# One product for the last bias, last scores by chunk, and four small moves in an eight-core graph-attention kernel

## The chip, the cores and the metric

The kernel runs as one program on the 8 cores of one Trainium2 chip. Each core takes 8 of the 64 batches and never speaks to another core. The metric is the device time of the slowest core, in microseconds (us).

## The reference

For each batch, 128 rows of 384 numbers are normalised and rectified; two graph-attention layers follow, and their result is added to the input. With h the rows and the weights already per layer:

```
h = relu(layernorm(x))
for each of 2 layers:
    u_left, u_right = h (W_left h)^T / sqrt(384), h (W_right h)^T / sqrt(384)
    u = u_left on and above the diagonal, u_right below it, where adj is set
    e = exp(u) * adj ;  attention = e / (row sum of e + 1e-10)
    ctx = attention @ (h W_lin^T + b_lin)
    h = relu((ctx - mean) / (std + 1e-3) * a + b)
out = x + h
```

The products must be close to float32: TensorE multiplies in a shorter format (f32r), so that each operand is kept as a high part, the rounded value, and a low part, the value less the high part. Each product is made as three: high by high, high by low, low by high.

## The kernel before

A core's 8 batches are two groups of 4. Layer and group give four turns, t = 0 to 3; LAST is turn 3 (layer 1, group 1). A turn consists of:

- project: 6 blocks k of 128 weight columns (3 chunks of the left matrix, 3 of the right), each the 9 matmuls of L365. ScalarE rounds the result to nT high (L650), VectorE makes nT low (L885).
- linear: h W_lin for each batch (9 matmuls, L407); the bias is added by VectorE (L891), except for the last batch of the last turn, where TensorE puts the bias into the bank first (last_bias, L377) and ScalarE rounds straight from the bank (linear_with_bias, L661; low part L902).
- scores: h by nT, 9 matmuls for each batch (L465; 3 chunks c of 128, each with 3 products in score_part). VectorE merges the two sides (L920), multiplies by the adjacency (L928); ScalarE takes the exponential (L683); VectorE masks it (L935); ScalarE rounds it (L689) and VectorE makes the low part (L941).
- context: attention by linear, 3 matmuls for each batch (L524), and then the statistics and normalisation of the layer. In the last turn: square and sum on ScalarE (L670), root on GpSimd (L1243), scale, shift and residual on VectorE (L1011, L1022, L1033), store by DMA.

The last turn is worked in pieces. Its scores have three units: unit 0 holds batches 0 and 1, unit 1 batch 2, unit 2 batch 3. At its end TensorE runs project of batches 2 and 3, last_bias, scores of units 1 and 2, linear of batch 3, context of batch 2, context of batch 3.

In turn 0, group 1's input is still being normalised between the projections: x_square_root takes a root on ScalarE (L619) of moments from VectorE (L848), VectorE makes the reciprocal (L852) and a shift (L858), ScalarE normalises a batch (L634), TensorE turns it (x_turn, L315), ScalarE rounds the turned batch (L604) and VectorE makes its low part (L871).

There is no scheduler: each engine runs its list in the order in which it is written, and an instruction that waits for a semaphore holds up everything behind it on its engine. The order around the change is thus the order of the calls at the end of each engine's function, and the waits inside the functions below.

Of the kernel before, what the change touches and what calls it, by code (L numbers as in the profile page):

```python
# [5 lines left out]
def adj_gnn_kernel(nc, x, adj, adj_turned, W_left, W_right, W_lin_turned, b_lin, ln_a, ln_b, out):  # L6
# [46 lines left out]
    with ctx:  # L53
# [13 lines left out]
        bias_half = [sb(f"bias_half{p}", [128, H], f32r) for p in (HI, LO)]  # L67
        mean_of_rows = sb("mean_of_rows", [128, 128], f32r)
# [179 lines left out]
        OUT_PARTS = ((out_done, 1, 0, 0, 2), (out_done, 2, 0, 2, 4), (out_done, 4, 1, 0, 2), (out_done, 5, 1, 3, 4))  # L248
# [3 lines left out]
        def _(sp):  # L252
# [43 lines left out]
            for done, count, g, first, end in OUT_PARTS:  # L296
                sp.wait_ge(done, count)
                sp.dma_start(out_g[g][:, first:end], z[g][:, first:end, :]).then_inc(out_stored, 16)
# [3 lines left out]
        def _(pe):  # L302
# [67 lines left out]
            def last_bias():  # L370
# [5 lines left out]
                for half in (HI, LO):  # L376
                    pe.matmul(linear_bank(LAST, GROUP - 1)[:, 0:H], mean_of_rows[:, :], bias_half[half][:, :],  # L377
                              start=(half == HI), stop=False)
# [107 lines left out]
            def scores(t, u):  # L486
                first, end = units(t)[u]
                if t < LAST:
                    pe.wait_ge(ctx_normed_dve, 2 * (t - 1) + u + 1)
                elif u == 1:  # L490
                    pe.wait_ge(score_sum, PAIRS * t + 1)
                elif u == 2:
                    pe.wait_ge(linear_full, GROUP * t + 2)
                for b in range(first, end):
                    for c in range(CH):
                        if b == first and (t == LAST or u == 0):
                            pe.wait_ge(project_lo, blocks_done(t, CH + c, first if t == LAST else 0))
                        mm = score_part(t, u, b, c)
                mm.then_inc(score_mm, 1)

# [78 lines left out]
            scores(LAST, 1)  # L579
            scores(LAST, 2)  # L580
# [5 lines left out]
        def _(act):  # L586
# [133 lines left out]
            project(0, 2)  # L720
            x_turn(1, 1)
            x_square_root(1, 2, 4)
# [19 lines left out]
            for t in range(1, LAST):  # L742
# [23 lines left out]
                if t == 1:  # L766
                    act.wait_ge(bias_centred, 1)
                    act.activation(bias_half[HI][:, :], bias_row[:, LAYERS - 1, :], ACT.Copy).then_inc(bias_hi, 1)
# [10 lines left out]
            for k in range(BLOCKS):  # L779
                project(LAST, k, 2, 4)  # L780
                if k == 1:
                    context_square(LAST, 0)
                    context_square(LAST, 1)
            exponent(LAST, 1)
            exponent_high(LAST, 1)
            exponent(LAST, 2)
            exponent_high(LAST, 2)
# [6 lines left out]
            for half in range(2):  # L794
                own = slice(half * H // 2, (half + 1) * H // 2)
                act.wait_ge(out_done_pool, half + 1)
# [3 lines left out]
        def _(dve):  # L800
# [130 lines left out]
            def exponent_mask(t, u):  # L931
# [4 lines left out]
                                  ALU.mult).then_inc(exp_masked, 1)  # L936

# [167 lines left out]
            for t in range(1, LAST):  # L1105
# [39 lines left out]
                if t == 1:  # L1145
# [3 lines left out]
                    dve.tensor_tensor(bias_half[LO][:, :], bias_row[:, LAYERS - 1, :],  # L1149
# [161 lines left out]
```

## Time and profile before

| | us |
|---|---|
| median of 3 runs | 123.32 (123.26 to 123.5) |
| the profiled execution | 123.68 |
| its span on the slowest core, core 0 | 122.0 |
| spans of the eight cores | 120.8 to 122.0 |
| TensorE matmul busy | 112.8 (92%), 676 matmuls |
| VectorE busy | 93.0 (76%) |
| ScalarE busy | 62.1 (51%) |
| GpSimd busy | 11.6 (10%) |

The span runs from the first to the last instruction of the core; the time of an execution also holds what lies around it, 1.68 us in the profiled one. In the rows below PE is TensorE's matmuls and PEld its weight loads, DVE is VectorE, ACT ScalarE, POOL GpSimd. A row of the timeline gives start, length, engine, line, operation, output<-inputs, shape, count, and in brackets how long the engine had been idle before it and which instruction ended that; where a row joins several instructions, the length runs from the first one's start to the last one's end. A matmul's printed length holds the time in which it passes through the array, so that the next one starts before it ends. The chain of waits is the sequence that ended last, followed back from the end of the program, with TensorE's pieces told end to end.

### The profile page before, as it was taken

How to read it: one execution, taken by the hardware profiler on the slowest of the kernel's cores; microseconds unless marked ns; L12 is line 12 of the kernel's file. 1: busy time of each engine (PE TensorE's matmuls, PEld its weight loads, DVE VectorE, ACT ScalarE, POOL GpSimd, SP SyncE). 2: the span in 40 equal slices, each digit the busy share in tenths (PEclk: the TensorE clock that was granted, in tenths of full speed). 3: DMA queues.
4: the chain of work that ended last, by engine and by line, in shares of the span. 5: the costliest groups of instructions: out<-in, count | busy, mean ns of one | idle time of the engine just before them, and what ended most of it. 6: DMA issues, size and time to landing. Idle time of an engine off the chain costs nothing.

```text
span 122.0 us, 1892 instructions; the slowest of 8 cores (120.8 to 122.0 us)
## 1 busy us (share of the span) xinstructions
PE 112.8 (92%) x676; PEld 102.3 (84%) x676; DVE 93.0 (76%) x223; ACT 62.1 (51%) x131; POOL 11.6 (10%) x30
## 2 busy tenths in 40 slices
PE   6787999999999999999999999999999999999910
PEld 6655988878988888999988888999999999999700
DVE  0757588989976669776799989655969989688881
ACT  4143449395937415656445647637475314641640
POOL 6054000000000030000000030000002200020071
PEclk9999999999999999999999999999999999999996
DMA  3999977979930000000000000000000030300033
GB/s 97 170 241 266 349 161 123 277 132 86 262 123 3 5 0 0 0 0 0 0 5 0 0 0 0 0 0 5 0 0 3 0 129 5 129 0 0 0 129 129
DMA packets 8328, 8.63 MB, mean 71 GB/s; under 512 B 1280, under 2 KB 8320, under 8 KB 8320
## 3 DMA queue, kind: packets, MB, share of 16 engines
q1 hardware_dynamic: 8032, 8.33, 27.4%
q10 hardware_dynamic: 288, 0.20, 0.5%
q8 instruction: 5, 0.08, 0.2%
q14 instruction: 3, 0.02, 0.1%
HBM read 6.95 MB, written 1.57 MB: 70 GB/s over the span
## 4 chain that ended last, share of the span: by engine, by line
PE 83%; DMA 5%; DVE 4%; ACT 2%; SPq 1%; issue 1%; POOL 1%
PE bank L365 41%; PE bank L407 16%; PE bank L465 13%; PE bank L524 6%; DMA x_in<-in_x_dram 5%; PE bank L415 2%; PE bank L332 2%; PE bank L315 2%; SPq L267 1%; SPq L259 1%; ACT e_full L683 1%; DVE bank L1022 1%; DVE u_sum L928 0%; DVE em_full L935 0%; DVE x_bn L844 0%
## 5 line engine op out<-in xcount | busy, mean ns | idle before, releaser
L365 PE MATMUL bank<-hT,w 128*128 128x512 f32 (+1 forms) x270 | 53.4, 350 | 0.0
L365 PEld LDWEIGHTS bank<-hT,w 128*128 128x128 f32 x270 | 43.3, 188 | 6.4
L650 ACT ACTIVATE nT<-bank 128x512 fp32r<-128x512 f32 (+1 forms) x30 | 15.2, 510 | 16.2 <-PE bank L365 16.1
L407 PE MATMUL bank<-w,hT 128*128 128x384 f32 x117 | 22.4, 340 | 0.0
L885 DVE TENSOR_TENSOR nT<-bank,nT 128x512 fp32r<-128x512 f32 (+1 forms) x30 | 17.2, 578 | 4.8 <-ACT nT L650 4.4
L407 PEld LDWEIGHTS bank<-w,hT 128*128 128x128 f32 x117 | 19.9, 188 | 0.2 <-ACT hT L604 0.2
L465 PE MATMUL bank<-nT,hT 128*128 128x256 f32 x144 | 18.7, 284 | 0.0
L465 PEld LDWEIGHTS bank<-nT,hT 128*128 128x128 f32 x144 | 18.0, 191 | 0.1
L656 ACT ACTIVATE h_lin<-lin_full 128x384 fp32r<-128x384 f32 x15 | 7.8, 525 | 8.4 <-DVE lin_full L891 8.2
L524 PE MATMUL bank<-h_lin,expT 128*128 128x386 f32 (+1 forms) x48 | 10.2, 342 | 0.2 <-ACT h_lin L661 0.2
L891 DVE TENSOR_TENSOR lin_full<-bank,bias_row 128x384 f32<-128x384 f32 x15 | 8.2, 550 | 1.9 <-PE bank L407 1.9
L683 ACT ACTIVATE e_full<-u_sum 128x256 f32<-128x256 f32 (+1 forms) x9 | 3.6, 395 | 11.6 <-DVE u_sum L928 11.6
L524 PEld LDWEIGHTS bank<-h_lin,expT 128*128 128x128 f32 x48 | 8.4, 188 | 1.1 <-issue 0.5
L896 DVE TENSOR_TENSOR h_lin<-lin_full,h_lin 128x384 fp32r<-128x384 f32 x15 | 8.1, 551 | 1.1 <-ACT h_lin L656 1.1
L1247 POOL TENSOR_TENSOR c_std<-c_mv,half_pow 128x4 f32<-128x4 f32 x2 | 2.0, 1022 | 57.2 <-DVE c_mv L966 57.2
L1243 POOL TENSOR_TENSOR c_root<-c_square,half_pow 128x2 f32<-128x2 f32 (+1 forms) x5 | 3.2, 637 | 43.0 <-ACT hT_full L670 43.0
L844 DVE BATCH_NORM_STATS2 x_bn<-x_in 128x6 f32<-128x384 f32 x8 | 4.4, 545 | 3.3 <-DMA x_in<-in_x_dram 3.3
L415 PE MATMUL bank<-w,hT 128*128 128x384 f32 x27 | 5.8, 358 | 0.6 <-ACT hT L604 0.6
L879 DVE TENSOR_TENSOR hT<-hT_full,hT 128x512 fp32r<-128x512 f32 x6 | 4.1, 690 | 2.4 <-ACT hT_full L644 2.2
L811 DVE TENSOR_TENSOR w<-w_raw,w 128x1152 fp32r<-128x1152 f32 x4 | 5.4, 1350 | 0.5 <-ACT w L596 0.5
L941 DVE TENSOR_TENSOR expT<-em_full,expT 128x256 fp32r<-128x256 f32 (+1 forms) x9 | 3.5, 393 | 2.8 <-ACT expT L689 2.6
L315 PE MATMUL bank<-ident,z 128*128 128x128 f32 x24 | 4.1, 280 | 1.6 <-DVE z L864 1.6
(86 smaller groups left out, 121.0 us busy)
## 6 DMA issues: line engine op xcount, KB each, us to landing
x_in<-in_x_dram SPq DMA_DIRECT2D x8, 192.0 KB, 8.0
w_raw<-in_L_gnn_W_left_dram SPq DMA_DIRECT2D x2, 576.0 KB, 9.1
w_raw<-in_L_gnn_W_right_dram SPq DMA_DIRECT2D x2, 576.0 KB, 11.1
out_dram<-z SPq DMA_DIRECT2D x3, 384.0 KB, 2.4
w_raw<-_L_gnn_W_lin_turned_dram SPq DMA_DIRECT2D x3, 192.0 KB, 5.4
w_raw<-_L_gnn_W_lin_turned_dram SPq DMA_DIRECT2D x1, 576.0 KB, 13.4
adjT<-in_adj_turned_dram SPq DMA_DIRECT2D x2, 256.0 KB, 7.3
adj_in<-in_adj_dram SPq DMA_DIRECT2D x2, 256.0 KB, 9.6
```

The costliest lines, as they stand in the source:

```text
L315: mm = pe.transpose(x_turn_bank(g, b)[:, c * 128:(c + 1) * 128], z[g][:, b, c * 128:(c + 1) * 128], ident[:, :])
L365: mm = pe.matmul(project_bank(k, first, end), w[ws][:, layer, m, o, c * 128:(c + 1) * 128], hT[g][hs][:, o, first * S:end * S], start=(i = ...
L407: mm = pe.matmul(linear_bank(t, b)[:, 0:H], hT[g][hs][:, c, b * S:(b + 1) * S], w[ws][:, layer, LIN, c, :], start=(i == 0 and not own_bias ...
L415: return pe.matmul(linear_bank(0, b)[:, 0:H], hT[0][hs][:, c, b * S:(b + 1) * S], w[ws][:, 0, LIN, c, :], start=start, stop=stop)
L465: mm = pe.matmul(score_bank(t, u)[:, (b - first) * 2 * S:(b - first + 1) * 2 * S], hT[group_of(t)][hs][:, c, b * S:(b + 1) * S], nT[ns][:, ...
L524: mm = pe.matmul(context_bank(t, b)[:, 0:wide], expT[es][:, b, :], h_lin[ls][:, b, 0:wide], start=(i == 0), stop=(i == 2))
L650: act.activation(nT[HI][:, c, first:end, m, :], project_bank(k, first, end).rearrange("p (b i) -> p b i", i=S), ACT.Copy).then_inc(project ...
L656: act.activation(h_lin[HI][:, b, 0:H], lin_full[:, b, :], ACT.Copy).then_inc(linear_hi, 1)
L811: dve.tensor_tensor(w[LO][:, layer, m], w_raw[:, n % RAWS], w[HI][:, layer, m].bitcast(f32), ALU.subtract).then_inc(weight_lo[n], 1)
L885: dve.tensor_tensor(nT[LO][:, c, first:end, m, :], project_bank(k, first, end).rearrange("p (b i) -> p b i", i=S), nT[HI][:, c, first:end, ...
L891: dve.tensor_tensor(lin_full[:, b, :], linear_bank(t, b)[:, 0:H], bias_row[:, layer_of(t), :], ALU.add).then_inc(linear_full, 1)
L896: dve.tensor_tensor(h_lin[LO][:, b, 0:H], lin_full[:, b, :], h_lin[HI][:, b, 0:H].bitcast(f32), ALU.subtract).then_inc(linear_lo, 1)
```

## The change

Six edits:

1. The last bias becomes one matmul. Its high and low halves lay in two tiles and were summed over 128 rows with weights 1/128 each; now partitions 0 to 63 of one tile hold the high part, 64 to 127 the low part, and one matmul sums them with weights 1/64.
2. The scores of units 1 and 2 are no longer made one after the other. The nine products of unit 1 and the nine of unit 2 go in the order: unit 1 chunk 0, unit 1 chunk 1, unit 2 chunk 0, unit 1 chunk 2, unit 2 chunk 1, unit 2 chunk 2.
3. On VectorE the merge of unit 2 (score_mask) stands ahead of the exponential's mask of unit 1 (exponent_mask).
4. The rounding of unit 2's exponential goes from ScalarE to VectorE, as a copy.
5. The residual of batch 1 leaves VectorE, which did it in one instruction: ScalarE rectifies, GpSimd adds the input. The store of batches 0 and 1 waits for GpSimd too.
6. In turn 0 the root of batches 2 and 3 of group 1 (one instruction for both) stands ahead of the rounding of turned batch 1 on ScalarE.

TensorE around the last bias, before; L377 is the bias, L465 the scores, L407 the last linear:

```order
L377 MATMUL bank<-bias_half,mean_of_rows 128x384 [waits bias_hi,bias_lo,const_base,project_lo]
L377 MATMUL bank<-bias_half,mean_of_rows 128x384
L465 MATMUL bank<-nT,hT 128x256 [waits project_lo,score_sum]
L465 MATMUL bank<-nT,hT 128x256 x2
L465 MATMUL bank<-nT,hT 128x256 [waits project_lo]
L465 MATMUL bank<-nT,hT 128x256 x2
L465 MATMUL bank<-nT,hT 128x256 [waits project_lo]
L465 MATMUL bank<-nT,hT 128x256 x2
L465 MATMUL bank<-nT,hT 128x256 [waits project_lo,linear_full]
```

and the same place after, where the lines have become L379 and L467:

```order
L379 MATMUL bank<-bias_halves,mean_of_half 128x384 [waits bias_hi,bias_lo,const_base,project_lo]
L467 MATMUL bank<-nT,hT 128x256 [waits project_lo,score_sum]
L467 MATMUL bank<-nT,hT 128x256 x2
L467 MATMUL bank<-nT,hT 128x256 [waits project_lo]
L467 MATMUL bank<-nT,hT 128x256 x2
L467 MATMUL bank<-nT,hT 128x256 [waits project_lo,linear_full]
L467 MATMUL bank<-nT,hT 128x256 x2
L467 MATMUL bank<-nT,hT 128x256 [waits project_lo]
```

One bias product is gone, and the three products that begin unit 2 (the row that also waits for linear_full) now stand ahead of the third chunk of unit 1.

VectorE at the same place, before; L920 is the merge, L928 the product with the adjacency, L935 the mask, L941 the low part, L1033 the residual, L902 the low part of the last linear:

```order
L920 COPY_PREDICATED bank<-tri,bank 128x128 [waits score_mm]
L928 TENSOR_TENSOR u_sum<-bank,adj_in 128x128 [waits score_merged]
L935 TENSOR_TENSOR em_full<-e_full,adjT 128x128 [waits score_exp]
L920 COPY_PREDICATED bank<-tri,bank 128x128 [waits score_mm]
L928 TENSOR_TENSOR u_sum<-bank,adj_in 128x128 [waits score_merged]
L941 TENSOR_TENSOR expT<-em_full,expT 128x128 [waits exp_hi]
L935 TENSOR_TENSOR em_full<-e_full,adjT 128x128 [waits score_exp]
L1033 SCALAR_TENSOR_TENSOR z<-z,x_in 128x384 [waits out_shifted_dve]
L941 TENSOR_TENSOR expT<-em_full,expT 128x128 [waits exp_hi]
L902 TENSOR_TENSOR h_lin<-bank,h_lin 128x384 [waits linear_hi]
```

and after:

```order
L932 COPY_PREDICATED bank<-tri,bank 128x128 [waits score_mm]
L940 TENSOR_TENSOR u_sum<-bank,adj_in 128x128 [waits score_merged]
L932 COPY_PREDICATED bank<-tri,bank 128x128 [waits score_mm]
L947 TENSOR_TENSOR em_full<-e_full,adjT 128x128 [waits score_exp]
L940 TENSOR_TENSOR u_sum<-bank,adj_in 128x128 [waits score_merged]
L958 TENSOR_TENSOR expT<-em_full,expT 128x128 [waits exp_hi]
L947 TENSOR_TENSOR em_full<-e_full,adjT 128x128 [waits score_exp]
L953 CAST expT<-em_full 128x128 [waits exp_masked]
L958 TENSOR_TENSOR expT<-em_full,expT 128x128 [waits exp_hi]
L914 TENSOR_TENSOR h_lin<-bank,h_lin 128x384 [waits linear_hi]
```

Unit 2's merge has gone ahead of unit 1's mask, and a CAST of 128 columns stands where the residual of 384 columns stood.

ScalarE in turn 0, before; L650 is a projection's rounding, L604 the rounding of a turned batch, L619 the root, L634 the two normalisations:

```order
L650 ACTIVATE nT<-bank 128x4x128 [waits project_mm]
L604 ACTIVATE hT<-bank 128x3x128 [waits xturn_mm]
L619 ACTIVATE x_root<-x_mv,eps_col 128x2 [waits x_moments]
L634 ACTIVATE z<-x_in,x_shift,x_rstd 128x384 [waits x_shifted] x2
L604 ACTIVATE hT<-bank 128x3x128 [waits xturn_mm]
```

and after:

```order
L662 ACTIVATE nT<-bank 128x4x128 [waits project_mm]
L631 ACTIVATE x_root<-x_mv,eps_col 128x2 [waits x_moments]
L616 ACTIVATE hT<-bank 128x3x128 [waits xturn_mm]
L646 ACTIVATE z<-x_in,x_shift,x_rstd 128x384 [waits x_shifted] x2
L616 ACTIVATE hT<-bank 128x3x128 [waits xturn_mm]
```

The root and the rounding of turned batch 1 have changed places. The diff, without the declarations of the renamed tiles:

```diff
...
-        OUT_PARTS = ((out_done, 1, 0, 0, 2), (out_done, 2, 0, 2, 4), (out_done, 4, 1, 0, 2), (out_done, 5, 1, 3, 4))
+        OUT_PARTS = ((out_done, 1, 0, 0, 2), (out_done, 2, 0, 2, 4), (out_done, 3, 1, 0, 2), (out_done, 4, 1, 3, 4))
         STORES = len(OUT_PARTS) + 2
...
                 sp.wait_ge(done, count)
+                if (g, first) == (1, 0):
+                    sp.wait_ge(out_done_pool, 1)
                 sp.dma_start(out_g[g][:, first:end], z[g][:, first:end, :]).then_inc(out_stored, 16)
...
                 pe.wait_ge(bias_lo, 1)
-                for half in (HI, LO):
-                    pe.matmul(linear_bank(LAST, GROUP - 1)[:, 0:H], mean_of_rows[:, :], bias_half[half][:, :],
-                              start=(half == HI), stop=False)
+
+                pe.matmul(linear_bank(LAST, GROUP - 1)[:, 0:H], mean_of_half[:, :], bias_halves[:, :], start=True,
+                          stop=False)
...
                     pe.wait_ge(ctx_normed_dve, 2 * (t - 1) + u + 1)
-                elif u == 1:
-                    pe.wait_ge(score_sum, PAIRS * t + 1)
-                elif u == 2:
-                    pe.wait_ge(linear_full, GROUP * t + 2)
                 for b in range(first, end):
                     for c in range(CH):
-                        if b == first and (t == LAST or u == 0):
-                            pe.wait_ge(project_lo, blocks_done(t, CH + c, first if t == LAST else 0))
+                        if b == first and u == 0:
+                            pe.wait_ge(project_lo, blocks_done(t, CH + c))
                         mm = score_part(t, u, b, c)
                 mm.then_inc(score_mm, 1)
+
+            def last_scores():
+
+                def part(u, c):
+                    pe.wait_ge(project_lo, blocks_done(LAST, CH + c, 2))
+                    return score_part(LAST, u, u + 1, c)
+
+                pe.wait_ge(score_sum, PAIRS * LAST + 1)
+                part(1, 0)
+                part(1, 1)
+                pe.wait_ge(linear_full, GROUP * LAST + 2)
+                part(2, 0)
+                part(1, 2).then_inc(score_mm, 1)
+                part(2, 1)
+                part(2, 2).then_inc(score_mm, 1)
...
             last_bias()
-            scores(LAST, 1)
-            scores(LAST, 2)
+            last_scores()
             linear(LAST, 3)
...
             project(0, 2)
+            x_square_root(1, 2, 4)
             x_turn(1, 1)
-            x_square_root(1, 2, 4)
             x_normalise(2)
...
                     act.wait_ge(bias_centred, 1)
-                    act.activation(bias_half[HI][:, :], bias_row[:, LAYERS - 1, :], ACT.Copy).then_inc(bias_hi, 1)
+                    act.activation(bias_halves[:, :], bias_row[:, LAYERS - 1, :], ACT.Copy).then_inc(bias_hi, 1)
             for k in range(BLOCKS):
...
                     context_square(LAST, 1)
+            rectify(LAST, 1)
             exponent(LAST, 1)
...
             exponent(LAST, 2)
-            exponent_high(LAST, 2)
             linear_with_bias(LAST, 3)
...
                 own = slice(half * H // 2, (half + 1) * H // 2)
-                act.wait_ge(out_done_pool, half + 1)
+                act.wait_ge(out_done_pool, half + 2)
                 act.dma_start(out_g[1][:, 2, own], z[1][:, 2, own]).then_inc(out_stored, 16)
...
                                   ALU.mult).then_inc(exp_masked, 1)
+
+            def exponent_high(t, u):
+                own = slice(*units(t)[u])
+                dve.wait_ge(exp_masked, PAIRS * t + u + 1)
+                dve.tensor_copy(expT[HI][:, own, :], em_full[:, own]).then_inc(exp_hi, 1)
...
                     dve.wait_ge(bias_hi, 1)
-                    dve.tensor_tensor(bias_half[LO][:, :], bias_row[:, LAYERS - 1, :],
-                                      bias_half[HI][:, :].bitcast(f32), ALU.subtract).then_inc(bias_lo, 1)
+                    dve.tensor_tensor(bias_halves[64:128, :], bias_row[64:128, LAYERS - 1, :],
+                                      bias_halves[64:128, :].bitcast(f32), ALU.subtract).then_inc(bias_lo, 1)
...
             score_add(t, 1)
+            score_mask(t, 2)
             exponent_mask(t, 1)
-            score_mask(t, 2)
             score_add(t, 2)
...
             exponent_mask(t, 2)
-            residual(t, 1, 2)
+            exponent_high(t, 2)
             exponent_low(t, 2)
...
                 pool.memset(eps_last[:, :], EPS_SUM * EPS_LN).then_inc(const_base, 1)
-                pool.memset(mean_of_rows[:, :].bitcast(f32), 1.0 / 128).then_inc(const_base, 1)
+                pool.memset(mean_of_half[:, :].bitcast(f32), 1.0 / 64).then_inc(const_base, 1)
                 pool.wait_ge(const_base, 7)
...
-            def residual(t, b):
-
+            def residual(t, b, parts):
                 g = group_of(t)
-                pool.wait_ge(out_rectified, 1)
-                for half in range(2):
-                    own = slice(half * H // 2, (half + 1) * H // 2)
+                pool.wait_ge(out_rectified, b)
+                for part in range(parts):
+                    own = slice(part * H // parts, (part + 1) * H // parts)
                     pool.tensor_tensor(z[g][:, b, own], z[g][:, b, own], x_in[g][:, b, own],
...
             context_std(LAST, 0, 2)
+            residual(LAST, 1, 1)
             context_std(LAST, 2, 3)
...
             last_denominator(3)
-            residual(LAST, 2)
+            residual(LAST, 2, 2)
```

## Rows read from the trace of the kernel before

**Rows 1.** Chain of waits, 22 to 26 us; columns: start, length, what held it
```profile
22.79 0.33 PE bank L315 x3
...
25.23 0.50 PE bank L315 x3
```

**Rows 2.** Timeline, 23 to 26 us; columns: start, length, engine, line, operation [idle before]
```profile
23.32 0.49 ACT L604 ACTIVATE hT<-bank 128x384 fp32r<-128x384 f32 x1
23.35 0.18 DVE L848 BATCH_NORM_AGGREGATE x_mv<-x_bn 128x2 f32<-128x6 f32 x1
23.45 0.55 DVE L891 TENSOR_TENSOR lin_full<-bank,bias_row 128x384 f32<-128x384 f32 x1
23.69 0.30 ACT L619 ACTIVATE x_root<-x_mv,eps_col 128x2 f32<-128x2 f32 x1
24.02 0.17 DVE L852 RECIPROCAL x_rstd<-x_root 128x2 f32<-128x2 f32 x1
...
24.30 0.55 DVE L871 SCALAR_TENSOR_TENSOR hT<-bank,hT 128x384 fp32r<-128x384 f32 x1
24.42 1.31 ACT L634 ACTIVATE z<-x_in,x_shift,x_rstd 128x384 f32<-128x384 f32 x2 [0.43 <-DVE x_shift L858]
...
25.18 0.31 PEld L315 LDWEIGHTS bank<-ident,z 128*128 128x128 f32 x3 [0.39 <-ACT z L634]
```

**Rows 3.** Chain of waits, third turn's second scores, and last turn's end
```profile
97.69 2.15 PE bank L465 x18
...
110.38 0.35 PE bank L377 x2
110.73 1.22 PE bank L465 x9
```

**Rows 4.** Timeline, 110 to 116 us
```profile
110.31 0.61 DVE L1022 SCALAR_TENSOR_TENSOR z<-z,c_inv,b_row 128x384 f32<-128x384 f32 x1
...
110.84 0.42 DVE L885 TENSOR_TENSOR nT<-bank,nT 128x256 fp32r<-128x256 f32 x1
111.18 0.55 DVE L1033 SCALAR_TENSOR_TENSOR z<-z,x_in 128x384 f32<-128x384 f32 x1
111.98 0.30 DVE L920 COPY_PREDICATED bank<-tri,bank 128x128 f32<-128x128 uint32 x1 [0.25 <-PE bank L465]
...
112.86 1.73 PE L407 MATMUL bank<-w,hT 128*128 128x384 f32 x9
112.98 0.29 DVE L935 TENSOR_TENSOR em_full<-e_full,adjT 128x128 f32<-128x128 f32 x1 [0.38 <-ACT e_full L683]
...
113.51 0.29 DVE L928 TENSOR_TENSOR u_sum<-bank,adj_in 128x128 f32<-128x128 f32 x1
...
114.18 0.29 DVE L935 TENSOR_TENSOR em_full<-e_full,adjT 128x128 f32<-128x128 f32 x1 [0.18 <-ACT e_full L683]
...
114.42 0.68 PE L524 MATMUL bank<-h_lin,expT 128*128 128x386 f32 x3
114.50 0.31 ACT L689 ACTIVATE expT<-em_full 128x128 fp32r<-128x128 f32 x1 [0.36 <-DVE em_full L935]
114.72 0.47 ACT L661 ACTIVATE h_lin<-bank 128x384 fp32r<-128x384 f32 x1
...
115.20 0.49 ACT L670 ACTIVATE hT_full<-bank 128x384 f32<-128x384 f32 x1
115.22 0.56 DVE L902 TENSOR_TENSOR h_lin<-bank,h_lin 128x384 fp32r<-128x384 f32 x1
...
115.34 0.94 PE L524 MATMUL bank<-h_lin,expT 128*128 128x386 f32 x3 [0.23 <-ACT h_lin L661]
```

**Rows 5.** Timeline, 117 to 119 us: block 2's rectification and residual
```profile
117.56 0.52 ACT L700 ACTIVATE z<-z 128x384 f32<-128x384 f32 x1 [0.45 <-DVE z L1022]
...
118.16 1.14 POOL L1263 TENSOR_TENSOR z<-z,x_in 128x192 f32<-128x192 f32 x2 [0.30 <-ACT z L700]
```

**Rows 6.** Timeline of VectorE, 9.6 to 10.2 us: its own rounding copy
```profile
9.73 0.33 DVE L837 CAST w<-w_raw 128x384 fp32r<-128x384 f32 x1
```

More of the change, by code:

```diff
@@ L66, in adj_gnn_kernel @@
         bias_row = sb("bias_row", [128, LAYERS, H])
-        bias_half = [sb(f"bias_half{p}", [128, H], f32r) for p in (HI, LO)]
-        mean_of_rows = sb("mean_of_rows", [128, 128], f32r)
+        bias_halves = sb("bias_halves", [128, H], f32r)
+        mean_of_half = sb("mean_of_half", [128, 128], f32r)
         a_row = sb("a_row", [128, H])
```

## The prediction

> **What bounds the kernel now.** I read the chain of waits first. From the first turned batches to the last scores it is TensorE's pieces laid end to end, and only two of its places near the change are longer than their like. The turning of group 1's batch 2 takes 0.50 us where the batch before took 0.33 [rows 1]: TensorE waits 0.17. And nine products of the last scores take 1.22, while eighteen elsewhere take 2.15, which is 0.119 each or 1.075 for nine [rows 3]: it waits 0.145. Then I read the timelines around both, for who is waited for. After the scores the chain leaves TensorE and runs through VectorE and ScalarE to the last store, so there each engine's queue has to be followed. A cut on the chain before that point shifts everything behind it, since no fixed arrival (a load) stands in it any more.
>
> The two timelines show these habits, which I use as rules of this trace: an instruction that waits for another engine starts 0.03 to 0.05 after that one's end (the mask ends at 114.47, the rounding starts at 114.50 [rows 4]); one that is only next in its queue starts about 0.08 before its forerunner's end on VectorE (23.45 against 23.53) and 0.12 on ScalarE (23.69 against 23.81) [rows 2].
>
> **The root moved up.** Before, ScalarE rounds turned batch 1 from 23.32 to 23.81, and the root starts at 23.69, though the moments it needs end at 23.53. The reciprocal follows at 24.02, the normalisation at 24.42, which is 0.40 later, and TensorE's weight load at 25.18 had been idle 0.39 for it [rows 2]. After, the root starts at 23.57 and ends at 23.87. The reciprocal could follow at 23.90, but in VectorE's queue stands the linear sum, which ends at 23.99; the reciprocal comes at 23.91 at the earliest. So it gains 0.11, the normalisation starts at 24.31, the weight load at 25.07. Of TensorE's 0.17 I take 0.11 as recovered; the rest is a weight load that still can't be hidden. The price: the rounding of turned batch 1 now runs 23.75 to 24.24. Behind it VectorE's low part started at 24.30 and can start at 24.27, so nothing is later. Bounds: nothing, if the reciprocal is held by the linear sum to its very end (24.02 again), and 0.17, the whole wait. Term: −0.11.
>
> **One bias product.** Two products take 0.35 [rows 3]; one goes: −0.175 on TensorE. The halves themselves are made in turn 1, by the same two instructions as before, off the chain.
>
> **Scores by chunk.** The wait of 0.145 is that of unit 1's third chunk for VectorE's last low part, which ends at 111.26 [rows 4]. Counted along the chain, TensorE begins the scores at 110.73 and would reach the third chunk six products later, at 111.45; it gets on at 111.59. With the bias product gone it would be there at 111.27 and wait 0.32, so that the bias alone would give nothing. With three products of unit 2 put before it, it arrives at 110.73 − 0.175 + 9 × 0.119 = 111.63, which is 0.04 after the time at which it may go on. Both the bias and the wait are then gained: TensorE ends all the scores 0.32 earlier, at 111.95 + 1.075 − 0.32 = 112.71. Unit 1 alone ends 3 × 0.119 − 0.32 = 0.04 later, since three foreign products stand before its end.
>
> **Behind the scores.** On TensorE the last linear ended at 114.59 [rows 4] and now ends at 114.27. ScalarE's rounding of it started only at 114.72, because the rounding of unit 2's exponential held ScalarE from 114.50 to 114.81 [rows 4]. That rounding has gone to VectorE; so ScalarE starts at 114.31 (its exponential of unit 2 is done by 113.9: the product before it, worked out below, ends at 113.52, and it takes some 0.31 as the rounding does), 0.41 earlier, and ends at 114.78. TensorE's last context had been idle for exactly this instruction, and VectorE's low part at 115.22 too [rows 4]. Both move by 0.41, if VectorE is free.
>
> Is it? Unit 1's merge starts at 112.02 instead of 111.98 and its mask at 113.02 instead of 112.98. Unit 2's merge has taken the gap before it: its scores are there at 112.71, so it runs 112.75 to 113.05, within 0.03 of the mask's turn. Unit 2's product with the adjacency started at 113.51 because the merge stood before it; it now comes straight behind the mask, at 113.02 + 0.29 − 0.08 = 113.23, 0.28 earlier, and so does unit 2's mask: it ends at 114.47 − 0.28 = 114.19 [rows 4]. Then the new copy of 128 columns starts at 114.22. Its price has no row of its own: 0.33 is what VectorE's copy of three times the columns took [rows 6], and 0.17 what its reciprocal of two columns took [rows 2]. I take 0.21, a third of the columns being nearer the low end. The low part of unit 2 follows, some 0.29, to 114.75. The low part of the linear is due at 114.81 and needs that one to end by 114.89. Any copy up to 0.35 fits, so both ends of the range give the same time; each tenth above 0.35 costs a tenth.
>
> ScalarE's square of batch 2 had started at 115.20, behind the rounding that ended at 115.19; the context that it reads had ended at 115.10 [rows 4]. Now both end at 114.78, and it starts at 114.82: −0.38. Batch 3's branch moves by 0.41. From there the order of scales, shifts and residual is unchanged and VectorE runs them back to back, so the end moves with the lesser: −0.38. In this the bias and the wait hold 0.32 and the freed ScalarE the other 0.06.
>
> **The residual of batch 1.** VectorE loses an instruction on which nothing of the chain waited. ScalarE's rectification can start when the shift ends, 110.92 [rows 4], and at 0.52 [rows 5] is over by 111.5; ScalarE's next work is unit 1's exponential, due 112.7. GpSimd's addition takes at most 1.14, as the two halves of batch 2's did [rows 5], and at least one half's share of that, 0.57. Behind it in GpSimd's queue is the root of batch 2, which waits for ScalarE's square at 114.8. The store of batches 0 and 1 goes out earlier, and nothing waits for it before the end. Cost: nothing either way.
>
> There is one catch. GpSimd's addition would begin at 111.55, while VectorE's residual of batch 0 runs 111.18 to 111.73 [rows 4], and a late end would meet unit 1's mask at 113.02. No row before shows a VectorE instruction with two SBUF inputs wholly beside a GpSimd one, so I bound it: free overlap, end at 112.7; or one after the other, end at 111.73 + 1.14 = 112.87. Both lie before 113.02. The Trainium skill ("SBUF — State Buffer", section "SBUF: two separate sides") says that the port pair of VectorE and GpSimd is an exclusive lock: a VectorE instruction with two SBUF inputs, or in a two-port mode, and a GpSimd instruction that reads SBUF block one another for a whole instruction. By that rule the second bound holds, and the sum is the same by a margin of 0.15; no row before can test it.
>
> **The sum.** −0.11 − 0.38 = −0.49 us against the profiled execution of 123.68, that is 123.19; the median shown lies 0.36 lower, so I predict 123.32 − 0.49 = 122.83.
>
> **The rivals.**
>
> The root gives nothing (0.12): TensorE's wait stays 0.17, because the linear sum and not the root holds the reciprocal. For it: linear sum and root end at the same 23.99 [rows 2]. Against: VectorE's neighbours overlap by 0.08. Time 123.32 − 0.38 = 122.94.
>
> VectorE becomes the bound before the last context (0.08): the copy takes 0.55, as VectorE's residual of 384 columns does, instead of at most 0.35. For it: copy, low part and linear's low part now stand in one row behind unit 2's mask. Against: rows 6. The low part of the linear starts 0.20 late, and the end moves by 0.18 instead of 0.38: 123.03.
>
> The lock bites (0.05), and the kernel is slower: GpSimd still holds the port pair when VectorE wants to mask unit 1 at 113.02, and the whole row behind it waits (the product of unit 2, its exponential, mask, copy, low part, linear's low part). 0.14 of that is slack; so it decides from a hold of 0.63 on, that is GpSimd busy until 113.65. Were its addition to take twice the highest bound, 111.73 + 2.28 = 114.01, the mask would be 0.99 late: 122.83 + 0.85 = 123.68. Against: batch 2's halves took 1.14 beside a busy VectorE [rows 5].
>
> Nothing arrives (0.11): the 0.49 is real on one core's chain but too small beside what moves the slowest core; the cores' spans differ by 1.2 us, 120.8 to 122.0, and an execution is as long as the slowest. The time stays within 0.2% of before, about 123.2.
>
> **How the numbers follow.** The forecast has 0.64, with a range of its own from 122.65 to 123.0. Faster by more than 0.2% (0.25 us, about what a measurement of this kernel can tell from no change) are the forecast nearly whole, the first rival, and over half of the second: 0.79. Within 0.2%: 0.16. Slower: the lock, 0.05. The range 122.60 to 123.15 takes in the first two rivals and TensorE's full 0.17 and leaves out the lock and much of the last one.
>
> **What would show it.** The turning of batch 2 at 25 us: weight load 0.11 earlier against the products before it. The last scores: eighteen products without a step between the sixth and the tenth, 2.2 us in the chain. ScalarE's rounding of the last linear directly behind TensorE's end. The copy at 0.21 and VectorE waiting for ScalarE before the linear's low part, not the reverse. Core 0's span, 122.0 before, at about 121.5. GpSimd's addition over by 112.9. I am wrong if TensorE still waits at the third chunk, if the low part of the linear follows the low part of unit 2 without a gap, or if unit 1's mask starts behind GpSimd's end.

## The result and the profile after

The changed kernel takes 0.9974 of the time of the kernel before, with a 95% interval from 0.9961 to 0.9986: 0.32 us less, between 0.17 and 0.48. Its median is 123.02 us against 123.38 in the same comparison. The forecast was 0.49 less.

Two stretches of the trace say more than the whole time, since they come out the same within 0.02 us on all eight cores of an execution. Both are differences of unrounded starts and ends:

- the head: from the start of TensorE's first product for turned batch 1 to that for turned batch 2 of group 1;
- the tail: from the start of the (first) bias product to the end of the last residual.

| median over the cores, us | before | after |
|---|---|---|
| head | 2.551 | 2.430 |
| between head and tail | 85.048 | 85.048 |
| tail | 9.112 | 8.812 |
| ahead of the first turned batch, lowest to highest core | 5.37 to 5.79 | 5.39 to 6.03 |
| from the first turned batch to the head, lowest to highest core | 15.81 to 16.85 | 15.67 to 16.70 |
| behind the last residual, lowest to highest core | 2.62 to 2.91 | 2.70 to 3.04 |

The two stretches give 0.121 + 0.300 = 0.42, which lies in the interval of the measured 0.32. What comes ahead of the head and behind the tail (the last store) differs between cores and executions by as much as the whole change or more, and the time is that of the slowest core; so the last 0.1 between the two numbers is not resolved. Most of the difference lies between the second and the third turned batch: 3.59 to 4.62 before, 3.45 to 4.34 after. On the way there the chain of waits before goes through the load of x_in, 6.35 on core 0, the slowest, and 5.17 on core 6, one of the fastest. Which core is the slowest is thus mostly settled ahead of the head: it was core 0 before and is core 2 after. Core 0's span went from 122.0 to 120.7 and not to the forecast's 121.5, because this stretch was 0.85 shorter on it (16.00 against 16.85). The page's sums hardly move: TensorE has 675 matmuls instead of 676, GpSimd 12.7 us busy instead of 11.6.

The ends of the head before, beside [rows 2]:

```profile
22.63 0.49 PE L315 MATMUL bank<-ident,z 128*128 128x128 f32 x3
...
25.18 0.55 PE L315 MATMUL bank<-ident,z 128*128 128x128 f32 x3
```

The head after, timeline of the slowest core, to be set beside them:

```profile
22.60 0.49 PE L317 MATMUL bank<-ident,z 128*128 128x128 f32 x3
...
23.32 0.18 DVE L860 BATCH_NORM_AGGREGATE x_mv<-x_bn 128x2 f32<-128x6 f32 x1
23.42 0.55 DVE L903 TENSOR_TENSOR lin_full<-bank,bias_row 128x384 f32<-128x384 f32 x1
...
23.54 0.29 ACT L631 ACTIVATE x_root<-x_mv,eps_col 128x2 f32<-128x2 f32 x1
23.74 0.47 ACT L616 ACTIVATE hT<-bank 128x384 fp32r<-128x384 f32 x1
23.88 0.15 DVE L864 RECIPROCAL x_rstd<-x_root 128x2 f32<-128x2 f32 x1
...
24.27 1.31 ACT L646 ACTIVATE z<-x_in,x_shift,x_rstd 128x384 f32<-128x384 f32 x2
...
25.02 0.31 PEld L317 LDWEIGHTS bank<-ident,z 128*128 128x128 f32 x3 [0.27 <-ACT z L646]
25.03 0.55 PE L317 MATMUL bank<-ident,z 128*128 128x128 f32 x3
```

The root starts 0.03 behind its moments, and the reciprocal at 23.88, 0.05 behind the root and 0.08 before the linear sum's end: the queue, not the root, sets it now, as worked out. The weight load's wait fell from 0.39 to 0.27.

The chain of waits after, beside [rows 1] and [rows 3]:

```profile
25.20 0.38 PE bank L317 x3
...
110.25 0.18 PE bank L379
110.42 2.16 PE bank L467 x18
112.58 1.56 PE bank L409 x9
114.14 0.54 PE bank L537 x3
...
114.70 0.02 ACTq L680
...
114.76 0.07 ACT hT_full L682
```

The turned batch's piece went from 0.50 to 0.38. Eighteen score products take 2.16, as in an undisturbed stretch, against 1.22 for the first nine. And the chain now stays on TensorE through the last linear (L409) and batch 2's context (L537), and goes from there, over one wait instruction (L680), straight to ScalarE's square (L682). Before, it was told to leave TensorE behind unit 1's scores, and to pass through unit 2's exponential and ScalarE's two roundings. The ends of the tail before, beside [rows 4]:

```profile
110.22 0.51 PE L377 MATMUL bank<-bias_half,mean_of_rows 128*128 128x384 f32 x2
...
118.78 0.56 DVE L1033 SCALAR_TENSOR_TENSOR z<-bank,x_in 128x384 f32<-128x384 f32 x1
```

The timeline of the tail after:

```profile
110.08 0.34 PE L379 MATMUL bank<-bias_halves,mean_of_half 128*128 128x384 f32 x1
...
110.26 2.32 PE L467 MATMUL bank<-nT,hT 128*128 128x256 f32 x18
...
111.04 0.55 DVE L1050 SCALAR_TENSOR_TENSOR z<-z,x_in 128x384 f32<-128x384 f32 x1
111.42 1.05 POOL L1279 TENSOR_TENSOR z<-z,x_in 128x384 f32<-128x384 f32 x1 [3.96 <-ACT z L712]
...
112.42 1.73 PE L409 MATMUL bank<-w,hT 128*128 128x384 f32 x9
...
112.90 0.29 DVE L947 TENSOR_TENSOR em_full<-e_full,adjT 128x128 f32<-128x128 f32 x1
...
113.98 0.68 PE L537 MATMUL bank<-h_lin,expT 128*128 128x386 f32 x3
114.10 0.23 DVE L953 CAST expT<-em_full 128x128 fp32r<-128x128 f32 x1
114.18 0.49 ACT L673 ACTIVATE h_lin<-bank 128x384 fp32r<-128x384 f32 x1 [0.45 <-PE bank L409]
114.36 0.29 DVE L958 TENSOR_TENSOR expT<-em_full,expT 128x128 fp32r<-128x128 f32 x1
114.71 0.56 DVE L914 TENSOR_TENSOR h_lin<-bank,h_lin 128x384 fp32r<-128x384 f32 x1
114.76 0.49 ACT L682 ACTIVATE hT_full<-bank 128x384 f32<-128x384 f32 x1
...
118.34 0.56 DVE L1050 SCALAR_TENSOR_TENSOR z<-bank,x_in 128x384 f32<-128x384 f32 x1
```

ScalarE's rounding of the last linear (114.18) starts 4.10 behind the bias product; before it was 4.50. VectorE's copy takes 0.23. Its low part of the linear (114.71) starts behind ScalarE's rounding, with the low part of unit 2 just over. But batch 2's square (L682) starts 4.68 behind the bias product, against 4.98 before: it gained 0.30, while the rounding in front of it on ScalarE gained 0.40.

### The profile page after: what moved, and what is told of

The parts are those of the page before. It is cut to its first block, busy times and chain, and to the rows that moved or that the text cites. A ratio compares the mean times of both kernels' runs of the same rounds, so it can differ in the third digit from the quotient of the medians.

```text
span 121.6 us, 1892 instructions; the slowest of 8 cores (120.7 to 121.6 us)
## 1 busy us (share of the span) xinstructions
PE 113.3 (93%) x675; PEld 103.1 (85%) x675; DVE 93.2 (77%) x223; ACT 62.3 (51%) x131; POOL 12.7 (10%) x31
## 4 chain that ended last, share of the span: by engine, by line
PE 85%; DMA 5%; DVE 3%; SPq 1%; issue 1%; POOL 1%; ACT 0%; ACTq 0%
PE bank L367 41%; PE bank L409 17%; PE bank L467 14%; PE bank L537 7%; DMA x_in<-in_x_dram 5%; PE bank L417 2%; PE bank L334 2%; PE bank L317 2%; SPq L267 1%; SPq L259 1%; DVE bank L1039 1%; DVE x_bn L856 0%; POOL c_root L1260 0%; DVE z L1050 0%; DVE bank L1028 0%
## 5 line engine op out<-in xcount | busy, mean ns | idle before, releaser
L409 PE MATMUL bank<-w,hT 128*128 128x384 f32 x117 | 22.4, 340 | 0.0
L409 PEld LDWEIGHTS bank<-w,hT 128*128 128x128 f32 x117 | 19.9, 188 | 0.2 <-ACT hT L616 0.2
L467 PE MATMUL bank<-nT,hT 128*128 128x256 f32 x144 | 18.5, 284 | 0.0
L467 PEld LDWEIGHTS bank<-nT,hT 128*128 128x128 f32 x144 | 18.0, 191 | 0.0
L537 PE MATMUL bank<-h_lin,expT 128*128 128x386 f32 (+1 forms) x48 | 10.2, 342 | 0.2 <-ACT h_lin L673 0.2
L537 PEld LDWEIGHTS bank<-h_lin,expT 128*128 128x128 f32 x48 | 8.4, 188 | 1.0 <-issue 0.4
L417 PEld LDWEIGHTS bank<-w,hT 128*128 128x128 f32 x27 | 4.5, 188 | 1.7 <-ACT w L612 0.9
## 6 DMA issues: line engine op xcount, KB each, us to landing
w_raw<-_L_gnn_W_lin_turned_dram SPq DMA_DIRECT2D x1, 576.0 KB, 12.7
```

What stands on the lines that cost most here:

```text
L409: mm = pe.matmul(linear_bank(t, b)[:, 0:H], hT[g][hs][:, c, b * S:(b + 1) * S], w[ws][:, layer, LIN, c, :], start=(i == 0 and not own_bias ...
L417: return pe.matmul(linear_bank(0, b)[:, 0:H], hT[0][hs][:, c, b * S:(b + 1) * S], w[ws][:, 0, LIN, c, :], start=start, stop=stop)
L467: mm = pe.matmul(score_bank(t, u)[:, (b - first) * 2 * S:(b - first + 1) * 2 * S], hT[group_of(t)][hs][:, c, b * S:(b + 1) * S], nT[ns][:, ...
L537: mm = pe.matmul(context_bank(t, b)[:, 0:wide], expT[es][:, b, :], h_lin[ls][:, b, 0:wide], start=(i == 0), stop=(i == 2))
```

## The experiments

Most kernels are the changed one with one thing undone, or the one before with one or both of TensorE's edits; *GpSimd held* adds work to the changed kernel, and *waits swapped* alters the order of two waits in it. The numbers are medians over the eight cores of one profiled execution; a time is given only for *waits swapped*, the only one of them that was timed repeatedly. Starts are counted from the (first) bias product's start.

| kernel | head | last score product | square of batch 2 | low part of linear | tail |
|---|---|---|---|---|---|
| before | 2.551 | 2.516 | 4.982 | 5.005 | 9.112 |
| after | 2.430 | 2.216 | 4.682 | 4.624 | 8.812 |
| root back | 2.551 | 2.216 | 4.681 | 4.625 | 8.814 |
| units apart | 2.428 | 2.516 | 4.982 | 4.925 | 9.111 |
| ScalarE rounds | 2.428 | 2.216 | 4.681 | 4.736 | 8.823 |
| two bias products | 2.428 | 2.382 | 4.848 | 4.790 | 8.979 |
| merge behind | 2.432 | 2.216 | 4.682 | 4.809 | 8.889 |
| residual back | 2.429 | 2.216 | 4.681 | 4.828 | 8.903 |
| GpSimd held | 2.430 | 2.216 | 5.125 | 5.239 | 9.318 |
| waits swapped | 2.428 | 2.216 | 4.622 | 4.625 | 8.754 |
| before + chunks | 2.551 | 2.383 | 5.095 | 5.231 | 9.314 |
| before + one bias | 2.550 | 2.516 | 4.982 | 5.007 | 9.108 |
| before + TensorE's two edits | 2.551 | 2.216 | 4.928 | 5.064 | 9.151 |

**Root back.**

```diff
+            x_turn(1, 1)
             x_square_root(1, 2, 4)
-            x_turn(1, 1)
```

> The changed kernel with the root of batches 2 and 3 back behind the rounding of turned batch 1. Two stretches are read: the head, from the start of TensorE's first product for turned batch 1 to that for turned batch 2 (2.55 us before, 2.43 after), and the tail, from the start of the bias product to the end of the last residual (9.11 before, 8.81 after). Theory (TensorE's savings are the gain, in two independent places): head back at 2.55, tail unchanged at 8.81. Rival (the head is shorter only because inputs came at another time in the two executions): head stays at 2.43.

Head 2.551, tail 8.814. The head's 0.12 is this edit's, and neither stretch knows of the other.

**Units apart.**

```diff
                 part(1, 1)
+                part(1, 2).then_inc(score_mm, 1)
                 pe.wait_ge(linear_full, GROUP * LAST + 2)
                 part(2, 0)
-                part(1, 2).then_inc(score_mm, 1)
```

> The changed kernel with the nine products of unit 1 made before the nine of unit 2; one bias product, copy on VectorE and the rest as changed. Theory (order and bias product are worth 0.30 only together): TensorE reaches the third chunk 0.3 before VectorE's low part is there and waits for it, the last score product stands at the same 2.52 behind the bias product's start as in the kernel before, the last context's square comes where it came before, and the tail is 9.11. Rival (the freed ScalarE and VectorE make the tail shorter): the tail stays within 0.1 of 8.81.

The timeline of this kernel: bias product, scores, ScalarE's rounding of the last linear, batch 2's square.

```profile
109.56 0.34 PE L379 MATMUL bank<-bias_halves,mean_of_half 128*128 128x384 f32 x1
...
109.74 2.62 PE L467 MATMUL bank<-nT,hT 128*128 128x256 f32 x18
...
113.96 0.49 ACT L673 ACTIVATE h_lin<-bank 128x384 fp32r<-128x384 f32 x1 [0.53 <-PE bank L409]
...
114.54 0.49 ACT L682 ACTIVATE hT_full<-bank 128x384 f32<-128x384 f32 x1
```

The eighteen products need 2.62 instead of 2.32: TensorE waits 0.30 again. The rounding still comes early (4.40 against 4.50), because ScalarE is free; yet the square stands at 4.98 as before, and the tail at 9.11. A free ScalarE alone, without TensorE's gain, is worth nothing.

**ScalarE rounds.**

```diff
             exponent(LAST, 2)
+            exponent_high(LAST, 2)
             linear_with_bias(LAST, 3)
```

with VectorE's copy taken out.

> The changed kernel with the rounding of unit 2's exponential back on ScalarE, ahead of the rounding of the last linear. Theory (TensorE sets the tail, this edit only stops ScalarE from taking some of it back): ScalarE's rounding of the last linear starts 0.13 later, but batch 2's square, which also waits for TensorE, only 0.05 later: tail 8.86. Rival (the freed ScalarE is most of the gain): tail 9.0 or more.

```profile
109.59 0.34 PE L379 MATMUL bank<-bias_halves,mean_of_half 128*128 128x384 f32 x1
...
113.60 0.31 ACT L701 ACTIVATE expT<-em_full 128x128 fp32r<-128x128 f32 x1 [0.36 <-DVE em_full L948]
113.82 0.47 ACT L673 ACTIVATE h_lin<-bank 128x384 fp32r<-128x384 f32 x1
...
114.27 0.49 ACT L682 ACTIVATE hT_full<-bank 128x384 f32<-128x384 f32 x1
114.32 0.56 DVE L915 TENSOR_TENSOR h_lin<-bank,h_lin 128x384 fp32r<-128x384 f32 x1
```

ScalarE's rounding of the last linear is 0.13 later (4.23), as expected, but the square starts at the same 4.68: expected was 0.05 later, and the tail 8.86; it is 8.82. So the edit that frees ScalarE is worth 0.01 in the changed kernel. This is the run that shows the forecast's error.

**Before + chunks.** The kernel before, with last_scores() in place of the two calls of scores(); the two bias products stay.

> The kernel before with nothing changed but the order of the products of units 1 and 2, by chunk. Theory (the order saves TensorE 0.13, but unit 1 ends 0.24 later, and without the three moves on VectorE and ScalarE unit 2's chain hangs behind unit 1's): ScalarE's rounding of unit 2's exponential and with it that of the last linear come 0.24 later, tail 9.35, slower than before. Rival (what TensorE saves arrives at the end): tail 8.98.

The tail is 9.31, slower by 0.20 (expected 0.24). TensorE did gain 0.13, and the end lost 0.20: the order by chunk, by itself, makes unit 1 late (its mask stands at 2.98 instead of 2.76), and unit 2 was queued behind it (its mask at 4.18 instead of 3.96).

**Two bias products.**

```diff
-                pe.matmul(linear_bank(LAST, GROUP - 1)[:, 0:H], mean_of_half[:, :], bias_halves[:, :], start=True,
-                          stop=False)
+                for half in (HI, LO):
+                    pe.matmul(linear_bank(LAST, GROUP - 1)[:, 0:H], mean_of_half[:, :], bias_halves[:, :],
+                              start=(half == HI), stop=False)
```

> The changed kernel with two bias products again, both from the one new tile with weights 1/128. Theory (the order by chunk has taken TensorE's wait away, so one more product now costs its full time): the last score product stands at 2.39 instead of 2.22 behind the first bias product, and the tail is 8.81 + 0.175 = 8.99. Rival (behind the scores VectorE and ScalarE set the pace): tail 8.81 to 8.85.

Tail 8.98. With the wait gone, one product costs its 0.167.

**Merge behind.**

```diff
+            exponent_mask(t, 1)
             score_mask(t, 2)
-            exponent_mask(t, 1)
```

> The changed kernel with unit 2's merge on VectorE behind unit 1's mask again. Theory (batch 2's branch hangs on TensorE's context and not on this; batch 3's branch has 0.10 of slack, since the run with the rounding on ScalarE made it 0.11 later and the tail only 0.01 longer): unit 2's product comes 0.32 later, VectorE's low part of the last linear 0.17 later, tail 8.88. Rival (unit 2's chain sets the end): the full 0.17 or more, tail 8.98 to 9.13.

Low part of the linear 0.185 later, tail 8.89, 0.08 later.

**Residual back.** VectorE takes batch 1's residual again, between the copy and unit 2's low part; ScalarE's rectification and GpSimd's addition go.

> The changed kernel with batch 1's residual on VectorE again, between the copy and the low part of unit 2's exponential; none on ScalarE and GpSimd for that batch. Theory: VectorE's low part of the last linear comes 0.21 later, of which batch 3's branch has 0.10 in hand: tail 8.92. Rival (an idle VectorE takes it without cost, as in the kernel before): tail 8.81 to 8.83.

Low part 0.20 later, tail 8.90, 0.09 later. These last runs give a rule: the tail is the later of two branches, batch 2's, which ends 4.13 behind the start of the square, and batch 3's, which ends 4.08 behind the start of the linear's low part. In the changed kernel these are 8.81 and 8.70, so batch 3's branch has 0.11 in hand. All thirteen kernels of the table keep to it within 0.02 us; the last three of this section were run after it was written down.

**GpSimd held.**

```diff
             residual(LAST, 1, 1)
+            for i in range(2):
+                pool.tensor_tensor(spare[i][:, :], x_in[1][:, i, :], x_in[1][:, 2 + i, :], ALU.add)
```

> The changed kernel with two more additions of 384 columns from SBUF to SBUF on GpSimd behind batch 1's residual, into tiles that nobody reads, so that GpSimd is busy from 1.34 to about 4.4 us behind the bias product, while VectorE masks, copies and subtracts from SBUF. Theory of the lock (a VectorE instruction with two SBUF inputs waits for the end of GpSimd's instruction): unit 1's mask, due at 2.82, starts or ends only at about 3.4, tail 9.25 or more. Rival (they run side by side, as the trace of the changed kernel suggests, where GpSimd's addition took 1.05 though it began 0.17 before VectorE's residual had ended): mask at 2.82, no VectorE instruction over 0.05 longer, tail 8.81 to 8.88.

```profile
112.00 2.04 POOL L1295 TENSOR_TENSOR spare<-x_in 128x384 f32<-128x384 f32 x2
...
112.19 0.30 DVE L933 COPY_PREDICATED bank<-tri,bank 128x128 f32<-128x128 uint32 x1
112.47 0.70 DVE L948 TENSOR_TENSOR em_full<-e_full,adjT 128x128 f32<-128x128 f32 x1
113.09 0.28 DVE L941 TENSOR_TENSOR u_sum<-bank,adj_in 128x128 f32<-128x128 f32 x1
...
113.55 0.64 DVE L959 TENSOR_TENSOR expT<-em_full,expT 128x128 fp32r<-128x128 f32 x1 [0.18 <-ACT expT L702]
```

GpSimd is busy from 112.00 to 114.04 with two additions of 1.02 and 1.06 us; the first ends at 113.02. VectorE's mask of unit 1 (L948, two SBUF inputs) begins on time and takes 0.70 instead of 0.29: it ends at 113.17, 0.15 behind GpSimd's first addition. The low part of unit 1 (L959) takes 0.64 instead of 0.29 and ends 0.15 behind the second. The tail is 9.32, 0.51 longer. VectorE's merge (L933) and product (L941), which read TensorE's banks, are not lengthened (0.30 and 0.28). The theory of the lock holds for a VectorE instruction that comes while GpSimd is at work, and its rival falls. The other direction isn't shown: GpSimd's addition in the changed kernel began 0.17 before VectorE's residual ended and took 1.05, and the second addition here began 0.19 before the end of unit 1's mask and took 1.06, against 1.02 for the first; whether the first part of such an addition needs no port, these runs don't tell.

**Before + one bias.** The kernel before with the one product.

> The kernel before with nothing changed but the one bias product. Theory: TensorE is 0.175 earlier at the scores and waits that much longer at unit 1's third chunk; the last score product stays at 2.52 behind the bias product and the tail at 9.11. Rival (a product less is time won): tail 8.94 to 8.98.

Last score product 2.516, tail 9.108: a product less, and nothing won. With *units apart* this shows that the one product is worth nothing without the order by chunk, in either kernel. The order without the one product depends on the other engines: it loses 0.20 in *before + chunks*, and in *two bias products*, with the moves on VectorE, ScalarE and GpSimd in place, the tail is 8.98, 0.13 shorter than before.

**Before + TensorE's two edits.** One bias product and the order by chunk, and nothing on the other engines.

> The kernel before with the one bias product and the order by chunk, TensorE's two edits, and none on VectorE, ScalarE and GpSimd. The runs so far fit a rule: the tail is the later of two branches, the start of batch 2's square + 4.13 and the start of VectorE's low part of the last linear + 4.08. Theory: TensorE has its last score product at 2.22 as in the changed kernel, but unit 2's chain hangs behind unit 1's mask and ScalarE rounds the last linear at 4.56 only (4.10 in the changed kernel); the low part starts at 5.06, the tail is 9.14, no better than before, and all of TensorE's 0.30 is lost. Rival (TensorE's saving arrives by itself, since undoing each of the other edits cost 0.09 at most): tail 8.81 to 8.95.

```profile
110.92 0.34 PE L376 MATMUL bank<-bias_halves,mean_of_half 128*128 128x384 f32 x1
...
111.10 2.32 PE L464 MATMUL bank<-nT,hT 128*128 128x256 f32 x18
...
113.74 0.29 DVE L948 TENSOR_TENSOR em_full<-e_full,adjT 128x128 f32<-128x128 f32 x1 [0.38 <-ACT e_full L696]
...
114.94 0.29 DVE L948 TENSOR_TENSOR em_full<-e_full,adjT 128x128 f32<-128x128 f32 x1 [0.18 <-ACT e_full L696]
...
115.26 0.31 ACT L702 ACTIVATE expT<-em_full 128x128 fp32r<-128x128 f32 x1 [0.36 <-DVE em_full L948]
115.48 0.47 ACT L674 ACTIVATE h_lin<-bank 128x384 fp32r<-128x384 f32 x1
...
115.85 0.48 ACT L683 ACTIVATE hT_full<-bank 128x384 f32<-128x384 f32 x1
115.99 0.56 DVE L915 TENSOR_TENSOR h_lin<-bank,h_lin 128x384 fp32r<-128x384 f32 x1
```

TensorE's eighteen products take 2.32, all of its 0.30 is there, and the tail is 9.151, 0.04 longer than before. Unit 2's mask (114.94) stands behind unit 1's (113.74) and the merge between them; the rounding of unit 2's exponential holds ScalarE to 115.57, the linear's rounding comes at 4.56, and the low part at 5.06 sets the end, 4.08 + 5.06 = 9.14. So the three moves on VectorE, ScalarE and GpSimd, whose single removal costs 0.01, 0.08 and 0.09, are together worth 0.34 of tail on top of TensorE's edits. With any one of them missing, batch 3's branch is 0.11 to 0.20 late, against a slack of 0.11; with all three missing it is 0.44 late.

**Waits swapped.**

```diff
             def context_square(t, b):
+                act.wait_ge(context_mm, GROUP * t + b + 1)
                 if t == LAST:
                     act.wait_ge(ctx_square, b + 1)
                 else:
                     act.wait_ge(zturn_lo, CH * GROUPS)
-                act.wait_ge(context_mm, GROUP * t + b + 1)
```

and the same for ctx_square and last_eps in VectorE's scale.

> The changed kernel with the two waits ahead of the last turn's squares on ScalarE in the other order, and likewise the two ahead of the scales on VectorE: the wait that ends last (TensorE's context; ScalarE's epsilon) now stands first in the code. In both kernels batch 2's square starts 0.10 after its context's end, where an instruction with one wait starts 0.03 to 0.04 after, and a separate wait instruction stands in the trace between the two. Theory: the swap puts the late wait on the square itself, which starts 0.06 earlier; batch 2's branch sets the end, so the tail is 8.75 and the time 0.06 below the changed kernel's. Rival (the extra time belongs to the read of TensorE's bank, not to the second wait): tail 8.81.

```profile
109.40 0.34 PE L379 MATMUL bank<-bias_halves,mean_of_half 128*128 128x384 f32 x1
...
113.31 0.68 PE L537 MATMUL bank<-h_lin,expT 128*128 128x386 f32 x3
...
114.03 0.50 ACT L682 ACTIVATE hT_full<-bank 128x384 f32<-128x384 f32 x1
```

Batch 2's context ends at 113.99 and the square starts at 114.03; in the changed kernel it was 114.67 and 114.76. The tail is 8.754 on every core (8.752 to 8.755). The gain of 0.058 is the square's 0.060: batch 2's branch still ends 4.13 behind the square. VectorE's scale moved too, from 0.10 to 0.03 behind ScalarE's epsilon, which the tail doesn't show. Over five rounds the ratio to the kernel before is 0.9964 (0.9943 to 0.9986), below the changed kernel's 0.9974; the intervals overlap, so the time alone doesn't tell the two apart, the trace does. Its tail is the shortest in the table.

## Why the prediction was right, and where it was not

- **What bounds it.** Right for TensorE's two waits; the tail's first part hung on TensorE too, more than was read (below).
- **The root, −0.11:** −0.121, shown by *root back*. The reciprocal waits for the queue, as said, and the rest of TensorE's wait is still there.
- **Bias product and order, −0.32 together, nothing for the bias alone:** −0.300, and 0.00 alone. The terms were a little large: the product is worth 0.167 in *two bias products*, where 0.175 was taken, and the wait 0.133 (2.516 less 2.383 in *before + chunks*), where 0.145 was read from the chain's pieces. What the forecast didn't say is that this gain arrives only with the three moves on the other engines: without them the tail is 9.15 (*before + TensorE's two edits*).
- **The freed ScalarE, a further −0.06 for batch 2's branch:** nothing. This is the step that failed. I had taken batch 2's square for queued behind ScalarE's rounding because it starts 0.01 behind that one's end [rows 4]. But a queued instruction on ScalarE starts about 0.1 before its forerunner's end, by the very habit that the prediction had noted; a start 0.01 behind is a start on something else. The distance from batch 2's first context product to the square is 0.780 before and 0.780 after: TensorE set it in both. *ScalarE rounds* shows it from the other side: the square stays at 4.68, and the edit is worth 0.01. Where the square is really queued, in *before + TensorE's two edits*, it starts 0.10 before the rounding's end (115.85 against 115.95) and 0.34 behind the context's end. In ten of the thirteen kernels it starts 0.097 behind the context's end, whatever ScalarE did before it. That lag looked like a queue and belongs to the order of the two waits: in *waits swapped* it is 0.037. These 0.06 are what the forecast put down to ScalarE.
- **The copy:** 0.23 where 0.21 was taken, and far from 0.35; the low part of the linear waits for ScalarE, not for the copy, as said.
- **Batch 1's residual:** no cost, and GpSimd's addition is over at 112.47, 0.43 before the mask.
- **The sum:** −0.42 in the two stretches, −0.32 measured (0.17 to 0.48), −0.49 predicted. Root, bias product and order by chunk were on the right mechanism; the tail was over-sized by 0.08, of which 0.06 is the failed step.
- **The rivals.** The root did give its part. The copy didn't bind: the low part of the linear starts 0.03 behind ScalarE's rounding. Had it bound, its price was too high: *residual back* makes that low part 0.20 late, as the rival did, and costs 0.09 and not 0.20, since 0.11 is in hand there. "Nothing arrives" falls by the traces, in which head and tail are shorter on every core; the time alone, shorter by 0.14% to 0.39%, doesn't exclude a change within 0.2%. The lock didn't bite, but it is real: in *GpSimd held* VectorE's two instructions are not over until GpSimd's is, 0.41 and 0.35 late. Here the trace agrees with the Trainium skill ("SBUF — State Buffer", section "SBUF: two separate sides") on the exclusive pair, for a GpSimd instruction that starts first: 0.70 and 0.64 for instructions of 0.29. The margin in the changed kernel is 0.43, not the 0.15 that I gave it: the addition ended 2.39 behind the bias product, under both bounds (112.7 and 112.87, that is 2.47 and 2.65), since it took 1.05 and not 1.14 and its first 0.17 ran beside VectorE's residual.

## What to carry to other kernels

Count a tail as branches, each with the time at which its last input arrives, and give every edit the branch on which it acts; an edit that only feeds the branch with slack is worth nothing, and three such edits can together be what lets a saving elsewhere arrive. Removing work ahead of a wait lengthens the wait: ask first what the engine will wait for next, and fill that time with work that is ready. Before calling an instruction queued behind another, compare its start with how early queued instructions start on that engine elsewhere in the same trace.

## What the runs showed of the hardware

- An instruction of ScalarE with two waits in the code stands in the trace as a wait instruction (0.02 us), which has the line of the second wait, and then the work. Where the later of the two semaphores is the second in the code, the square starts 0.10 behind the producer's end; with the order swapped, 0.04. The order of two waits is worth 0.06 us on the path here.
- A VectorE instruction with two SBUF inputs whose turn comes while GpSimd adds two SBUF tiles ends 0.15 us behind GpSimd's instruction, twice in one run; instructions that read TensorE's banks run beside it at their usual length (0.28 to 0.30).
- A ScalarE instruction that is only next in its queue starts about 0.1 us before the recorded end of the one ahead of it (median 0.10 in the trace before), a VectorE instruction 0.08.
